# Two pieces of off-path work moved in a schedule bound by TensorE: landed rows three products sooner, theta's halves one row later

**Profile.** One profiled execution on the slowest core, in us unless ns is written; L12 is line 12 of the kernel. 1 busy time (PEld: TensorE's weight loads), 2 busy tenths in 40 slices (PEclk: granted clock), 3 DMA queues, 4 the chain that ended last, 5 costly groups with the idle time before them and its releaser, 6 DMA issues.

```text
span 960.1 us, 12918 instructions
## 1 busy us (share of the span) xinstructions
PE 946.1 (99%) x4164; PEld 755.3 (79%) x4164; DVE 693.0 (72%) x856; ACT 499.5 (52%) x620; POOL 33.8 (4%) x43
## 2 busy tenths in 40 slices
PE   7999999999999999999999999999999999999998
PEld 3466778888887788888888888888888888888887
DVE  5999989998986665555476665556765556588996
ACT  2266567656555454344454444345454444567874
POOL 0111012010110000000000000000000000000000
PEclk9999999999999999999999999999999999999999
DMA  8998888887674576676658666575676666669992
GB/s 339 407 388 315 341 321 350 292 309 254 230 241 155 198 260 230 221 251 220 200 177 309 235 232 224 191 239 189 230 266 222 229 239 227 201 215 325 402 405 109
DMA packets 83887, 249.30 MB, mean 260 GB/s; under 512 B 9200, under 2 KB 23024, under 8 KB 83824
## 3 DMA queue, kind: packets, MB, share of 16 engines
q1 hardware_dynamic: 76032, 232.10, 68.0%
q0 software_dynamic: 3520, 14.16, 4.1%
q10 hardware_dynamic: 4272, 2.23, 0.8%
HBM read 241.63 MB, written 6.82 MB: 259 GB/s over the span
## 4 chain that ended last, share of the span: by engine, by line
PE 95%; DMA 2%; DVE 1%; ACT 1%; SPq 0%; issue 0%; ACTq 0%; DVEq 0%
PE p_cur L937 17%; PE p_cur L939 17%; PE p_cur L938 17%; PE p_next L937 11%; PE p_next L939 11%; PE p_next L938 11%; PE p_cur L922 5%; DMA raw<-a_pieces 2%; PE p_first L1020 1%; PE p_rows L975 1%; PE p_turn L1009 1%; PE p_deg L986 1%; PE p_cur L960 1%; PE p_cur L959 1%; PE p_cur L961 1%; ACT a_hi L465 0%
## 5 line engine op out<-in xcount | busy, mean ns | idle before, releaser
L635 DVE TENSOR_TENSOR a_lo<-raw,a_hi 128x1024 fp32r<-128x1024 f32 x377 | 456.7, 1232 | 226.4 <-ACT a_hi L465 220.7
L465 ACT ACTIVATE a_hi<-raw 128x1024 fp32r<-128x1024 f32 x377 | 387.4, 1054 | 323.8 <-PE p_next L939 303.9
L937 PE MATMUL p_cur<-a_hi,v_hi 128*128 128x512 f32 x740 | 294.7, 398 | 0.6 <-issue 0.4
L939 PE MATMUL p_cur<-a_hi,v_lo 128*128 128x512 f32 x740 | 288.7, 390 | 0.0
L938 PE MATMUL p_cur<-a_lo,v_hi 128*128 128x512 f32 x740 | 288.3, 390 | 0.0
L937 PE MATMUL p_next<-a_hi,v_hi 128*128 128x512 f32 x448 | 177.8, 397 | 2.1 <-DVE v_lo L733 1.1
L939 PE MATMUL p_next<-a_hi,v_lo 128*128 128x512 f32 x448 | 174.6, 390 | 0.0
L938 PE MATMUL p_next<-a_lo,v_hi 128*128 128x512 f32 x448 | 174.4, 389 | 0.0
L937 PEld LDWEIGHTS p_cur<-a_hi,v_hi 128*128 128x128 f32 x740 | 139.0, 188 | 32.1 <-issue 3.8
L938 PEld LDWEIGHTS p_cur<-a_lo,v_hi 128*128 128x128 f32 x740 | 139.0, 188 | 31.0 <-issue 2.6
L939 PEld LDWEIGHTS p_cur<-a_hi,v_lo 128*128 128x128 f32 x740 | 138.9, 188 | 29.4
(11 more groups left out here) (127 smaller groups left out, 401.7 us busy)
## 6 DMA issues: line engine op xcount, KB each, us to landing
raw<-a_pieces SPq DMA_DIRECT2D x415, 512.0 KB, 4.8
nodes<-a_nodes POOLq DMA_DIRECT2D x12, 512.0 KB, 4.8
nodes<-a_nodes POOLq DMA_DIRECT2D x8, 640.0 KB, 6.6
bounce<-nat SPq DMA_DIRECT2D x18, 256.0 KB, 2.0
nat<-bounce SPq DMA_DIRECT2D x72, 64.0 KB, 2.0
vt<-x_t SPq DMA_DIRECT2D x8, 256.0 KB, 6.6
yt<-x_nat SPq DMA_DIRECT2D x7, 256.0 KB, 10.0
out<-nat ACTq DMA_DIRECT2D x7, 256.0 KB, 8.4
```

The lines of the kernel that those rows point to most:

```text
L465: nc.scalar.activation(a_hi[:, slot(i), :], raw[:, i % RAW_SLOTS, :], ACT.Copy).then_inc(hi_ready, 1)
L635: nc.vector.tensor_tensor(a_lo[:, slot(i), :], raw[:, i % RAW_SLOTS, :], a_hi[:, slot(i), :].bitcast(F32), ALU.subtract).then_inc(lo_ready, 1)
L937: nc.tensor.matmul(bank[:], vh, hi, start=starts and t == 0, stop=False)
L939: ins = nc.tensor.matmul(bank[:], vl, hi, start=False, stop=ends and t == PT - 1)
```

**Old kernel.**

| what | value |
|---|---|
| time, median of 3 runs | 963.15 us |
| the profiled execution | 962.32 us, span 960.1 us |
| TensorE matmul busy | 946.1 us, 99% of the span |
| VectorE busy | 693.0 us, 72% |
| ScalarE busy | 499.5 us, 52% |
| the chain that ended last | PE 95%, DMA 2%, DVE 1%, ACT 1% |
| granted TensorE clock | 1.0 |
| mean of one matmul of L938 into p_cur | 390 ns |

**Reference program.**

```python
# layer 0: x = layernorm(x + relu(inv_deg * (A' @ x) @ W.T + b)), A' = alpha*adj with its diagonal changed
# layer 1, a Chebyshev series of K = 5 terms:
tx_prev, tx_curr = (x, laplacian @ x)
tx_list = [tx_prev, tx_curr]
for _ in range(2, K):
    tx_next = 2.0 * (laplacian @ tx_curr) - tx_prev
    tx_list.append(tx_next)
    tx_prev, tx_curr = (tx_curr, tx_next)
return jnp.einsum('kni,kio,k->no', jnp.stack(tx_list, axis=0), theta, coeff)
# and at the end x = layernorm(x + layer1)
```

**Modification.** Landed rows are split six products behind the row's end and no longer nine. Theta's high and low halves (`th_split`, 128x512 on ScalarE and on VectorE) are made at the fourth piece from the end of row NB + 2, and no longer at the last piece of row NB + 1. No instruction is added or dropped.

```diff
             elif by_queue(g):
-                stages = [(1, "turn"), (9, "land")]
+                stages = [(1, "turn"), (6, "land")]
             else:
...
     term_split = {steps[g]["first"] - 5: g for g in term_rows}
-    theta_split = steps[NB + 1]["last"]
+    theta_split = steps[NB + 2]["last"] - 3
```

**Predicted.** The prediction took TensorE, busy 99% of the span, to bound the kernel, so only its stalls could be given back. 963.15 - 0.6 (theta) - 1.3 (landed rows) = 961.25, predicted as 961.3 us, range 960.3 to 962.6.

**After the run.** New time over old: 0.9982, so close to no change.

The changed kernel takes 961.67 us (median of 21 runs, 960.67 to 962.35), against 963.31 us of the kernel before on the same chip (21 runs, 962.26 to 964.16): a ratio of 0.9982, 95% interval 0.9976 to 0.9988, so 1.6 us less (1.2 to 2.3). The profiled execution took 961.84 us with a span of 959.6 us.

The account below looks back on a forecast made before the run.

Parts of the forecast that it names:

- TensorE bounds the kernel, so only its stalls can be given back: Whole kernel: TensorE is busy 99% of the span; between 312 and 340 us it has two stalls, 1.0 and 1.1 us.
- 0.6 of theta's 1.0 us goes, and the turn that follows gains nothing: At the first stall: L738 starts about 0.6 us sooner; in the next turn theta's half stands between, at 318.1 as before.
- The landing is near 324.6, L733 ends near 326, and the stall of 1.1 us goes with 0.2 us of refilling: First landed row: ScalarE stands until 324.6; TensorE, at L733's product at about 328.4, no longer waits, 1.3 us in sum.
- The other 17 landed rows win nothing: Landed rows other than the first: they show no stall, so there is nothing to win.
- ScalarE may wait a microsecond or two for a landing, and the splits, four pieces ahead at two products each, take it up: Other 17 landed rows: ScalarE and VectorE may wait a microsecond or two; splits running four pieces ahead should absorb it.
- The strongest way to slower: 0.2 us in each of 18 rows: Landed rows: splits queued behind early landings come late, 3.6 us above the sum, 964.9 us; slower by over 0.2%: chance 0.05.
- The sum, 1.9 us: Whole kernel: 0.6 us from theta and 1.3 us from landed rows, taken from 963.15 us, giving 961.25.

**Why the prediction was right, and where it was not.**

The prediction was 961.3 us, in a range of 960.3 to 962.6; the kernel took 961.67, against 963.31 of the kernel before on the same chip (ratio 0.9982, interval 0.9976 to 0.9988). **The main cause is that two stalls of TensorE, both in one stretch of 14 us at the start of the second sweep, were taken away or shortened:** the wait for the low half of the first landed row (L733; a landed row is one that comes back through DRAM before it is split) went from 1.13 us to nothing, and the wait for the low half of row NB, the first row of the sweep (L738), from 0.99 to 0.39 us. From VectorE's join of row NB (L659) to the last matmul the trace takes 643.91 us before and 641.94 after. With the landed rows alone moved it took 642.56 us (1.35 saved), with theta alone 643.25 (0.66 saved); 2.01 us together, against 1.97.

- *TensorE bounds the kernel, so only its stalls can be given back.* It held: TensorE is busy 99% of the span before and after, and the 1.13 and 0.60 us taken from the two stalls, with some 0.2 us of refilling that goes with the first, account for the 1.97.
- *0.6 of theta's 1.0 us goes, and the turn that follows gains nothing.* It held. Theta's low half no longer stands ahead of L738 on VectorE. L738 starts 4.08 us behind the join instead of 4.68, and the transpose of the next row starts 6.54 us behind it, where it was 6.41. The gain was 0.66 us with theta alone. Of the 0.39 us that stay at most some 0.3 can come from what still stands ahead of L738 on VectorE, a split of `x` and a join: its high half (L592) was done at 316.93 and L738 began at 317.25. No run took them away.
- *The landing is near 324.6, L733 ends near 326, and the stall of 1.1 us goes with 0.2 us of refilling.* It held. ScalarE stood 2.06 us and began the copy at 326.08 in a trace that comes to the join 1.48 us later than the one before, so at 324.6 by the clock of the latter; L733 ended at 327.44, so at 326.0. The stall is gone. From the start of the matmul ahead of the stall to the start of the one behind it (328.68 to 330.21 in the kernel before) it was 1.53 us where 0.23 is usual, so the stall cost 1.30 us with its refilling. The landed rows alone saved 1.35 us where 1.3 was summed.
- *The other 17 landed rows win nothing.* It held: with only the first one moved sooner the stretch took 641.93 us, against 641.94 with all 18.
- *ScalarE may wait a microsecond or two for a landing, and the splits, four pieces ahead at two products each, take it up.* The outcome held; the size and the reason did not. ScalarE waited in six of the 18 rows, by up to 3.0 us (nine rows and 3.3 us with the landed rows alone moved), and TensorE never showed it. But the cover is not four pieces at two products, some 11 us. With the landed rows split three products behind a row's end, ScalarE waited 3.9 to 9.3 us in every row, and the three waits of 7.4, 8.1 and 9.3 us stalled TensorE; 6.8 us and less did not. Two things make it less. The pieces ahead were partly used once: ahead of the stall at 706 us TensorE ran three products for `p_cur`, the row's own sum, in one go, from 699.11 to 703.19, at 1.36 us each. As ScalarE began the three waits, TensorE still had 8.3, 10.3 and 10.3 us of products before it (329.73 to 337.99, 512.46 to 522.77, 694.24 to 704.55). And the next product started 3.0 us behind each landing, since the landed row's copy and both halves of the next piece were made first; the prediction left these 3.0 us out, and in each of the three rows they are the larger part of what is missing. What is left, 5.3, 7.3 and 7.3 us, is also the three waits less the stalls that they caused (2.1, 0.8 and 2.0 us). So the term that was mis-sized is the cover, 5 to 7 us in these rows and not 11; at six products the longest wait uses 3 of it.
- *The strongest way to slower: 0.2 us in each of 18 rows.* It didn't come. With the landed rows at three products the stretch took 650.32 us, 8.4 more than at six, but from three rows only, and 3.4 us of it through TensorE's clock, which the prediction did not have.

The sum, 1.9 us, is a little above the 1.6 us between the medians and within the interval (1.2 to 2.3); the trace's 1.97 us is nearer to it. The join of row NB comes at 311.69 to 313.68 us in the six traces, so single executions scatter by more than either part of the change is worth alone. How far the stretch behind the join repeats from one execution of a kernel to the next was not measured; the two kernels that were expected to agree there do so to 0.01 us.

**What to carry to other kernels.**

When one engine is busy 99% of the span, list its stalls one by one and ask of each which instruction ended it and what stood ahead of that instruction in its own queue: here two waits of a microsecond gave all of the gain, and nothing of the work had to change. (Others were left alone, the longest 4.4 us for the load of `yt` at the start.) Moving a stage that waits for a transfer nearer to it is free only while the engine's lead covers the wait. Count the lead in the products that really come next, not in the usual ones, and take off the time from the landing to the next product, 3.0 us here. If the gain is smaller than the scatter of the runs, compare the traces between two fixed instructions with the noisy part left out.

**What the runs showed of the hardware that had not been expected.**

A short stall of TensorE can cost almost twice its length. With the landed rows split three products behind, two stalls of 1.96 and 1.84 us were followed by matmuls at half the clock (granted 0.50 between 342 and 344 us), each time costing 1.7 us more; that is the lower of the two levels, 1.2 against 2.4 GHz. That was one execution of 968.88 us; in two others of the same kernel the mean granted clock was 1.0. Stalls of 0.99 and 1.13 us in the kernel before, and of 0.60 us in that one, left it at 1.00.

The Trainium skill, page "TensorE: Matmul & The Clock Gate", section "What's actually happening", says that the clock is full or half by how busy TensorE has been; the trace agrees, with 1.00 and 0.50. The same page of the Trainium skill, section "Wait — 56ns, not 53.3ns?", gives 426.7 ns from one 512-column matmul to the next at the lower level and 215.7 ns at the upper one. The trace has 430 ns at the lower (706.55 to 706.98), which agrees, and 227 ns at the upper (six matmuls of a product in 1.36 us), which is 11 ns more, in a kernel with one weight load to each matmul (4164 of each); here the measurement decides.

The way through DRAM is not always equally long. From the bounce's issue to the first load it is 2.06 us in the first landed row (320.44 to 322.50, kernel after), but 4.99 us in the second landed row of the fourth sweep (691.77 to 696.76, and 4.32 us in that row of the kernel before); that row has ScalarE's longest wait, 3.0 us. Why that bounce took longer was not tried.
